# Earlier record fetches in the attention layers, and additions three items ahead in the edge stage of a graph network

## The edit

In the attention layers the fetch of the next records waits for a new semaphore, which VectorE raises when it has read the tile numbers out of the old records, in the first half of the sums. The one-hot of the next batch moves from the start of the scores to the second half of the sums, after the last multiplication. In the edge stage the additions (joins) run three items ahead of the sums, where they ran two ahead, with one more item gathered past the end; the records come for two items at a time in four buffers, where they came for four in two.

```diff
-                    kept = sem(f"sums_kept_{tag}")
+                    fl_read = [sem(f"slot_records_read_{tag}{q}") for q in range(NQ)]
...
                                     sp.wait_ge(gathered[b], (i + 1) * 16 * SLOTS)
                                     sp.sem_inc(gate_s, 1)
-                                    sp.wait_ge(kept, i * NB + b + 1)
+                                    sp.wait_ge(fl_read[b // PB], i + 1)
                                     sp.sem_inc(gate_s, 1)
                                     fetch(i + 1, b // PB)
...
                         def scores(i, b):
                             k = i * NB + b
-                            one_hot(*after(i, b))
...
                                 if f:
                                     last.then_inc(used[b], 1)
+                                    one_hot(*after(i, b))
...
                                     js = [dve.value_load(fl[b // PB][0:1, at + GS * u, R_J:R_J + 1], min_val=0, max_val=NT)
                                           for u in range(GPB)]
+                                    if b % PB == PB - 1:
+                                        dve.sem_inc(fl_read[b // PB], 1)
                                 dve.drain()
                             for u in range(GPB):
                                 V.tensor_copy(flat(acc1[:, ds(js[u], 1), :]),
                                               tot[b % 2][:, :, ds(ks[u] + GS * u, 1)].rearrange("p a c -> p (a c)"))
-                                last = V.drain()
-                            last.then_inc(kept, 1)
+                                dve.drain()
...
-                NH, NQ = 4, 2
+                NH, NQ, AHEAD = 4, 4, 3
                 Q = U // NQ
...
-                    fetch(n, 0)
+                    for q in range(-(-AHEAD // Q)):
+                        fetch(n, q)
...
-                    gather(n, 0)
-                    gather(n, 1)
+                    for u in range(AHEAD):
+                        gather(n, u)
...
-                    join(0, 0)
-                    join(0, 1)
+                    for u in range(AHEAD):
+                        join(0, u)
                     with dve.Fori(0, n) as i:
                         for u in range(U):
                             g, q = i * U + u, u // Q
-                            join(*following(*following(i, u)))
+                            join(*following(*following(*following(i, u))))
```

## The computation

```python
def _gat_layer(h, src, dst, Ws, Wd, a_s, a_d, bias):      # three rounds
    xs = (h @ Ws).reshape(N, H, C); xd = (h @ Wd).reshape(N, H, C)
    e = leaky_relu(sum(xs * a_s, -1)[src] + sum(xd * a_d, -1)[dst], 0.2)
    ex = exp(e - segment_max(e, dst)[dst])
    alpha = ex / (segment_sum(ex, dst)[dst] + EPS)
    return segment_sum(xs[src] * alpha[:, :, None], dst).reshape(N, H * C) + bias

# the third layer, for every edge
h = concatenate([x[row], edge_attr], axis=1)              # 128 + 128
h = relu(h @ w1a + b1a)                                   # 256
h = relu(h @ w1b + b1b)
h = h @ w1c + b1c
agg = segment_sum(h, col) / max(counts, 1)
```

## Where the time went without the edit

| | before |
|---|---|
| median of three runs | 8598.74 us (8597.5 to 8600.14) |
| the profiled execution, its own time | 8598.63 us |
| its span | 8596.9 us |
| busy: TensorE matmul, VectorE, ScalarE, GpSimd | 52%, 60%, 18%, 68% |
| gathers of the attention layers (line 1767) | 2400, from 1893.0 to 5139.2 us |

### Its profile

How to read it: one execution, slowest core, us unless ns; L and a number is a source line. 1 busy time by engine, 2 the same in 40 slices (tenths; PEclk the granted TensorE clock), 3 DMA queues, 4 the chain that set the end, 5 groups by cost and what they waited for, 6 DMA issues and landing times. The chain is left out here.

```text
span 8596.9 us, 82305 instructions
## 1 busy us (share of the span) xinstructions
PE 4495.6 (52%) x14536; PEld 2781.5 (32%) x14536; DVE 5140.8 (60%) x11795; ACT 1537.8 (18%) x3063; POOL 5813.8 (68%) x5427
## 2 busy tenths in 40 slices
PE   6288888843333433332333327777777764444442
PEld 5133333322333322222222223333333333333332
DVE  7299999976766646566466664655665334333333
ACT  1312222231112211111211112111111120000002
POOL 1577777726777567776677762777777348888884
PEclk8688888855555655555655556999999865555555
DMA  2533333444333333333333332555555414444445
GB/s 60 155 67 65 64 65 65 62 93 111 104 107 106 88 93 107 108 108 89 102 107 109 107 94 88 167 165 167 167 167 165 70 25 36 36 36 36 36 36 111
DMA packets 658399, 804.99 MB, mean 94 GB/s; under 512 B 289378, under 2 KB 496661, under 8 KB 657174
## 3 DMA queue, kind: packets, MB, share of 16 engines
q0 software_dynamic: 317424, 531.92, 30.8%
q1 hardware_dynamic: 340902, 272.29, 10.2%
HBM read 575.15 MB, written 228.61 MB: 93 GB/s over the span
## 5 line engine op out<-in xcount | busy, mean ns | idle before, releaser
L1767 POOL DMA_INDIRECT big<-table_layer,slot_records_L x2400 | 2307.6, 961 | 920.6 <-issue 762.6
L2408 POOL DMA_INDIRECT sums_by_source<-msg,to x800 | 1251.5, 1564 | 260.4 <-issue 190.4
L1786 PE MATMUL own_ps_L<-of_tile_L,big 50*128 50x16 f32 x1224 | 284.1, 370 | 2091.7 <-DVE fade_L L1871 2077.3
L981 POOL DMA_INDIRECT big<-table_layer,idx_L x912 | 967.4, 1061 | 413.9 <-issue 294.2
L2014 POOL DMA_INDIRECT big<-table_layer,rec_m x904 | 876.5, 970 | 275.5 <-issue 267.2
L1786 PEld LDWEIGHTS own_ps_L<-of_tile_L,big 50*128 50x128 f32 x1224 | 272.0, 324 | 2163.7 <-issue 2148.9
L2045 PE MATMUL ps<-big,w 128*128 128x512 f32 x1792 | 857.1, 623 | 0.0
L1057 PE MATMUL sums_L<-h,ident 128*128 128x512 f32 x1344 | 705.8, 674 | 149.1 <-DVE h L1137 149.1
L1893 DVE TENSOR_TENSOR_SCAN big<-h,products_L 128x1122 f32<-128x1122 f32 x300 | 747.6, 2492 | 24.7
L2350 PE MATMUL psM<-h,same 128*128 x1600 | 413.4, 440 | 641.1 <-issue 638.1
L1778 PE MATMUL psH_L<-w,h 128*128 128x256 f32 x1584 | 665.6, 602 | 24.7 <-DMA h<-in_edges 24.7
(11 more groups left out here) (440 smaller groups left out, 7537.5 us busy)
## 6 DMA issues: line engine op xcount, KB each, us to landing
hidden_edge_parts<-big SPq DMA_DIRECT2D x72, 768.0 KB, 3.6
hidden_edge_parts<-big SPq DMA_DIRECT2D x72, 640.0 KB, 3.2
big<-table_layer,slot_records_L POOLq DMA_INDIRECT x2400
h<-in_edges SPq DMA_DIRECT2D x75, 384.0 KB
h<-in_edges SPq DMA_DIRECT2D x72, 320.0 KB, 3.0
table_layer<-xr SPq DMA_DIRECT2D x49, 298.0 KB, 3.1
big<-table_layer,idx_L POOLq DMA_INDIRECT x912
big<-table_layer,rec_m POOLq DMA_INDIRECT x904, 2.9
```

Of the source, the lines that this page charges most:

```text
L981: G.indirect_dma_start(out=g[b][:, u, s, :], out_offset=None, in_=table, in_offset=bass.IndirectOffsetOnAxis(ap=at, axis=0)).then_inc(gath ...
L1767: G.indirect_dma_start(out=ring[b][:, s, :], out_offset=None, in_=tab1_d[l], in_offset=bass.IndirectOffsetOnAxis(ap=fl[q][:, at + s, R_POS ...
L1786: last = PE.matmul(own_ps[:, c * SLOTS:(c + 1) * SLOTS], own1T[:, c * P:(c + 1) * P], of_tile[b % 2][:, :], start=True, stop=True)
L2408: G.indirect_dma_start(out=sum_d[s], out_offset=bass.IndirectOffsetOnAxis(ap=to[u][:, s:s + 1], axis=0), in_=msg[u][:, s, :], in_offset=No ...
```

## A guess before measuring

GpSimd's indirect gathers were taken to set the pace, so only stage ends and stray waits count: 8598.7 - 6.4 + 0.7 - 3 + 6.25 = about 8596.5 us. The forecast was 8596 us, range 8585 to 8606 us.

## Timing with the edit

Slower: a run takes 4.2% more time than it did.

| | before | after |
|---|---|---|
| median | 8601.55 us (8597.5 to 8609.6, 8 runs) | 8961.11 us (8948.65 to 8981.75, 8 runs) |
| ratio after to before, 95% interval | | 1.0419 [1.0407, 1.0430] |
| profiled execution, its own time | 8598.63 us | 8963.52 us |
| its span | 8596.9 us | 8961.8 us |
| attention layers, first to last gather | 1893.0 to 5139.2: 3246.2 us | 1896.2 to 5505.5: 3609.3 us |

The kernel became 4.2% slower. The two traces put it in one place: the attention layers take 363 us more, and all else together about as long as before. TensorE's clock is no part of it there: between 4400 and 5000 us, in the third attention layer, the granted clock was 0.58 of full speed before and 0.57 after.

A forecast was written before the change was run, and what follows sets the result against it.

The forecast's parts named there:

- the record fetch now leaves when the records have been read, before the second half of the sums: Attention loop: VectorE no longer sits out 2.13 us until the records land; in mid loop GpSimd hides that.
- the moved one-hot: Attention layers: the one-hot's 0.23 us now lies in each layer's tail, 0.7 us back in all.
- no steady pitch can fall below GpSimd's sixteen gathers: Attention loop: sixteen gathers of 0.95 us and 0.30 us gap cost 20.0 us a batch, however early the records.
- The 3 us that the prediction allowed for shorter waits for records: GpSimd's 157.9 us of record waits, most put on starts of layers: an earlier fetch shortens some, 3 us less.
- the ends of layers give back about 6 us: Attention layer ends, where the last fetch is waited for: three layers give back about 3 x 2.1 = 6.4 us.
- a third extra item costs 6.25 us at the end of the edge stage: Edge loop: joining three items ahead gathers one more item past the end, adding 6.25 us at the stage's end.
- TensorE falling to its lower clock in the edge stage: Edge stage: 7.39 us an item against 6.25; 56 of 224 items lose 64 us, 8661 us; slower by over 0.2%: 0.05.

## Looking back

### Why the prediction was wrong

The forecast was 8596 us and no difference worth the name; the kernel took 8961.11 us. The main cause of the loss: the one-hot of the next batch moved from the start of the scores to the second half of the sums, and the record fetch, which shares no data with it, stood at the end of a chain that begins with it. TensorE makes the own part of the next batch from the one-hot, and then the edge product; ScalarE copies the product; the sync engine stores the copy, and only behind that store does it issue the record fetch. So the fetch left about 19 us after the z addition (the step with which VectorE opens the scores of a batch), where it had left about 13.5 us after it, and GpSimd waited 538.4 us for records instead of 157.9 us.

The runs show each link. With this one move in the old kernel the time was 8961.32 us, as with the whole change; with the one-hot put back and the rest of the change left in it was 8607.73 us. Issuing the fetch ahead of the store, with the one-hot still late, gave 8608.2 us, and making the edge product ahead of the own part gave 8609.86 us. So both orders, the sync engine's and TensorE's, are needed for the loss, and either cut ends it.

The Trainium skill says in "PSUM — Partial Sum Buffer", section "Engine vs sequencer instructions", that matmuls start and complete in program order. The traces agree: in the batches read the edge product does not overtake the own part, though it uses none of its data. Written first, it started 8.5 us before the z addition of its batch (4513.26 against 4521.76); in the changed kernel it started 11.6 us behind it.

Point by point:

- The prediction said that the record fetch now leaves when the records have been read, before the second half of the sums. This is the step that failed. The prediction read the fetch's own condition and not its place in the queue, where the wait for the store stands ahead of it. The fetch left 17.9 to 19.7 us after the z addition in the changed kernel; where it was issued ahead of the store, it did leave when the records had been read, 6.2 us after that addition, and the loss was gone. The sync engine's waits of before show how little the condition could give by itself: 371.0 us in 147 waits, 2.5 us a fetch, behind 2365.7 us of waits for the store. With the one-hot put back the fetch leaves 10.4 to 12.0 us after the z addition instead of 13.5 to 13.8 us, and it is the store that then holds it.
- The prediction charged the moved one-hot with its 0.23 us in the tail of each layer, and with nothing in mid loop. That term was mis-sized with the same error: it priced the instruction by its duration. In mid loop its price was the 7.6 us by which TensorE's next instruction, and all that stood in line behind it, began later.
- That no steady pitch can fall below GpSimd's sixteen gathers was right, and it was taken for more than it says. It is a floor; I took it for the pitch. That GpSimd hardly waited for records in mid loop said that the loop through the records was shorter than GpSimd's, not by how much. The slack can be estimated from single batches of the timelines. From a batch's z addition to the fetch of the next records into its buffer took 13.8 us before; from a fetch to the gather that waited for it took 3.7 us (4733.77 to 4737.49 after); from a batch's first gather to its z addition took about 21.6 us (fifteen gathers of 1.255 us and 2.8 us from the start of the last). That is 39.1 us against 40.2 us for the 32 gathers of two batches: about 1 us of slack. With 19.4 us in the place of 13.8 us it is 44.7 us, an overrun of 4.5 us in two batches, or about 340 us in 150 batches. The loop measured 363 us more.
- The 3 us that the prediction allowed for shorter waits for records became 380.5 us more of such waits.
- That the ends of layers give back about 6 us was right in kind. GpSimd's waits after the first and after the third attention layer were 18.9 to 19.7 us in the two kernels with the old condition of the fetch and 17.1 to 17.8 us in the four with the new one, about 1.8 us a layer. The two long waits for records at the starts of the second and the third layer vary from 55.6 to 61.6 us over the six kernels, too much to say more.
- That a third extra item costs 6.25 us at the end of the edge stage: the item came, but the wait at the stage's end fell from 14.3 us to 9.6 us, which I had not looked for, and the stage took 1462.2 us against 1463.3 us.
- The prediction named one way to slower, TensorE falling to its lower clock in the edge stage. It did not come: the granted clock in mid stage was 0.96 after and 0.94 before.
- The prediction's sum, as its terms stand, gives 8596.25 us and not 8596.5 us; this changes nothing.

A rest stays open. The three kernels without the loss lie 9 to 11 us above before, where I expected to gain a few microseconds; the intervals of their ratios to before reach from 0.9997 to 1.0021. Their profiled executions (8628.0, 8615.7 and 8615.4 us) lie further above the one of before (8598.63 us) than their medians do, and half or more of that lies in the attention layers. From the first to the last gather these took 3263.8 us with the one-hot put back, 3257.9 us with the fetch ahead of the store and 3254.7 us with the edge product first, against 3246.2 us before. In the first attention layer a gather took 998 to 1003 ns with the edge product first and 976 to 978 ns before, over some 700 gathers. The last section shows which gathers are longer; that they make the rest is not shown.

### What to carry to other kernels

Before an instruction is moved on one engine, follow not only who uses its result but what stands behind that user in program order on its engine, and what stands behind the next user again, down to the DMA queues. An issue loop that waits for a store before an urgent fetch ties the two together: here that tie was worth 8961 against 8608 us. Where an engine never waits, the other loops have slack, but of unknown size: measure them (here the buffer's way from gather to next records, 39.1 us) against it (40.2 us) before calling a delay free. Where a fetch has to be early, put it ahead of slow waits in its queue, and look at which wait ends last there before loosening its own condition.

### What the runs showed of the hardware

In the first attention layer VectorE also makes two one-hots in bf16 for a count, and a gather that GpSimd starts while the larger one runs can take longer. In the kernel with the edge product first:

```profile
2508.74 1.36 DVE L1913 TENSOR_TENSOR big<-big 128x2176 bf16<-128x2176 bf16 x1 [0.20 <-issue]
2508.80 2.11 POOL L1767 DMA_INDIRECT big<-table_layer,slot_records_L  x1 [0.30 <-issue]
```

The gather took 2.11 us, where 0.95 us is usual, and outlasted the VectorE instruction by 0.8 us. In all six traces every gather of that layer that took over 1.5 us had started while such an instruction ran. There were 9 of them before and 11 with the one-hot alone moved, the two kernels with the old condition of the fetch; there were 18 in the changed kernel, and 24, 25 and 26 in the three kernels without the loss (one-hot put back, fetch ahead of the store, edge product first). Their time above 0.95 us sums to 8 and 9 us in the first two, to 19 us in the changed kernel, and to 23, 27 and 29 us in the last three. So how much of this falls on a layer depends on how the two engines meet.

The Trainium skill says in "SBUF — State Buffer", section "Who interferes with whom", that VectorE and GpSimd share a port pair, and that an instruction of VectorE with two inputs in SBUF contends with GpSimd's reads. The rows above agree with that in kind, and so do the multiplications of the sums, which read one of their two inputs from PSUM: the 68 gathers that started during them between 4400 and 5000 us of the kernel before took 0.95 to 0.96 us. No run here took the bf16 one-hots away, so that they make the rest of 9 to 11 us is not shown.
